# Splitting TensorE's side pieces and moving the norm's turns in a state-space phase

**Profiler page.** One profiled execution on the slowest core, in us unless ns is written; L12 is line 12 of the kernel. 1 busy time (PEld: TensorE's weight loads), 2 busy tenths in 40 slices (PEclk: granted clock), 3 DMA queues, 4 the chain that ended last, 5 costly groups with the idle time before them and its releaser, 6 DMA issues. The chain is left out here.

```text
span 2195.7 us, 29224 instructions
## 1 busy us (share of the span) xinstructions
PE 1848.8 (84%) x8076; PEld 1236.8 (56%) x8076; DVE 1612.8 (73%) x3598; ACT 1250.5 (57%) x2280; POOL 1192.5 (54%) x1040
## 2 busy tenths in 40 slices
PE   7799999977899999677787888668888699968888
PEld 4677777755677777233342433336665365656666
DVE  5757677753666766489899899978888455656887
ACT  5457666642666766576565765426665433415665
POOL 1336556541455656377887878835555123433555
PEclk9779999969999999899999999889998699978999
DMA  6023333300332333111111121202221000002223
GB/s 162 1 77 108 110 97 107 115 12 10 103 109 101 105 109 99 39 59 68 58 68 58 58 68 68 67 30 83 84 85 40 1 1 0 1 1 70 81 82 116
DMA packets 82950, 148.82 MB, mean 68 GB/s; under 512 B 14983, under 2 KB 22404, under 8 KB 82820
## 3 DMA queue, kind: packets, MB, share of 16 engines
q1 hardware_dynamic: 82820, 147.32, 21.0%
HBM read 143.60 MB, written 3.67 MB: 67 GB/s over the span
## 5 line engine op out<-in xcount | busy, mean ns | idle before, releaser
L892 POOL TENSOR_TENSOR mlp_hl<-mlp_h,mlp_hh 128x512 fp32r<-128x512 f32 x416 | 536.2, 1291 | 431.6 <-ACT mlp_hh L838 415.8
L838 ACT ACTIVATE mlp_hh<-mlp_h 128x512 fp32r<-128x512 f32 x416 | 261.5, 629 | 237.6 <-PE bank L910 114.8
L908 PE MATMUL bank<-mlp_xh,f_hi 128*128 128x512 f32 x800 | 334.6, 418 | 40.8 <-DVE mlp_h L772 18.8
L1762 POOL TENSOR_TENSOR ssm_dbu<-ssm_du,ssm_bs 128x512 f32<-128x512 f32 x256 | 317.7, 1271 | 62.5 <-DVE ssm_st L1665 31.9
L760 DVE SCALAR_TENSOR_TENSOR bank<-bank,bu_sb,mlp_sil 128x512 f32<-128x512 f32 x256 | 193.6, 756 | 171.0 <-ACT mlp_sil L850 164.5
L910 PE MATMUL bank<-mlp_xh,f_lo 128*128 128x512 f32 x800 | 319.1, 399 | 0.0
L909 PE MATMUL bank<-mlp_xl,f_hi 128*128 128x512 f32 x800 | 318.4, 398 | 0.0
L772 DVE TENSOR_TENSOR mlp_h<-bank,mlp_wb 128x512 f32<-128x512 f32 x384 | 265.5, 691 | 24.3 <-DVE bank L760 7.1
L1964 PE MATMUL bank<-ssm_sc,ident 128*128 128x512 f32 x512 | 271.1, 656 | 1.0 <-DVE ssm_sc L1677 1.0
L1864 ACT ACTIVATE bank<-ssm_delta,ssm_negA 128x512 f32<-128x512 f32 x256 | 171.2, 688 | 137.7 <-DVE ssm_st L1665 136.5
L908 PEld LDWEIGHTS bank<-mlp_xh,f_hi 128*128 128x128 f32 x800 | 153.2, 192 | 93.4 <-DVE mlp_h L772 29.1
(11 more groups left out here) (427 smaller groups left out, 3409.5 us busy)
## 6 DMA issues: line engine op xcount, KB each, us to landing
mlp_wb<-mlp_rows SPq DMA_DIRECT2D x512, 128.0 KB, 2.9
ssm_bs<-ssm_rows SPq DMA_DIRECT2D x64, 512.0 KB, 3.5
mlp_wb<-mlp_rows SPq DMA_DIRECT2D x128, 256.0 KB, 3.1
X<-in_L_attn_a_x SPq DMA_DIRECT2D x4, 512.0 KB, 5.8
out<-X SPq DMA_DIRECT2D x8, 256.0 KB, 3.7
st<-in_L_ffn_w SPq DMA_DIRECT2D x3, 512.0 KB, 4.8
mlp_rows<-mlp_wT SPq DMA_DIRECT2D x16, 64.0 KB
ssm_cw<-in_L_attn_a_conv_w SPq DMA_DIRECT2D x1, 512.0 KB, 3.5
```

The lines of the kernel that those rows point to most:

```text
L838: nc.scalar.activation(D["hh"][:, b, :], D["h"][:, b, :], ACT.Copy).then_inc(m_hh, 1)
L892: nc.gpsimd.tensor_tensor(D["hl"][:, b, :], D["h"][:, b, :], D["hh"][:, b, :].bitcast(FP32), ALU.subtract).then_inc(m_hl, 1)
L908: nc.tensor.matmul(dst, weights(k, q, 0), hi, start=start, stop=False)
L1762: G.tensor_tensor(D["dbu"][:, u % DBU_RING, :], D["du"][:, c % 2, blk, :], D["bs"][:, g % 2, n % GROUP, :], ALU.mult).then_inc(s_dbu, 1)
```

**Starting point.**

- median of 3 runs: 2202.04 us (2196.39 to 2210.44)
- profiled execution, its own time: 2197.4 us
- its span: 2195.7 us
- busy: TensorE, VectorE, ScalarE, GpSimd: 1848.8, 1612.8, 1250.5, 1192.5 us
- mean granted TensorE clock: 0.927 of full
- state-space phase: about 922 to 1460 us of the span
- second wide layer: about 690 to 922 us of the span

**Task.**

```python
xn = x * rsqrt(mean(x * x) + EPS) * norm_scale        # after a layer norm of x
hidden, gate = split(xn @ in_w + in_b)
conv = silu(sum(conv_w[k] * pad(hidden)[:, k:k+T] for k in range(4)) + conv_b)
ts, Bm, Cm = split(conv @ xproj_w)                    # 64, 16, 16 columns
delta = softplus(ts @ dt_w + dt_b)
# for each time step; 256 channels, 16 states n
new = exp(A * d_t) * state + d_t * B_t * h_t
y   = (sum_n(new * C_t) + D * h_t) * silu(gate)
x   = x + ssm @ out_w + out_b
```

**Patch.** In the state-space phase the four taps of a convolution product are issued in two pieces of two taps, and the first three of these four pieces come two turns earlier than the old whole ones, the first in the last turn of the half before. The result product becomes four pieces of two token groups in turns 9 to 12, and VectorE adds its two halves in turns 12 and 13. The norm's pieces, with ScalarE's side pieces around them, stand in other turns: ScalarE's xn0 in turn 2 (7 before), the statistics in 1 and 5 (2 and 6), GpSimd's pow1 in 8 (7). In the wide layers (kind 0) stage 0 moves two slots later, and the pieces that open the state-space phase inside the last wide layer move by one to three slots. The same instructions are issued as before.

```diff
@@ -541,10 +541,10 @@
 
 
                 if kind == 0:
-                    dve = [{0: -5, 4: 7, 5: 8}, {0: 12, 4: 25, 5: 26}]
+                    dve = [{0: -3, 4: 7, 5: 8}, {0: 14, 4: 25, 5: 26}]
                     pe = [{1: 2, 3: 4, 7: 10}, {1: 20, 3: 22, 7: 28}]
-                    act = [{1: -3, 2: 3, 3: 5, 7: 10}, {1: 14, 2: 21, 3: 23, 7: 28}]
-                    pool = [{0: -5, 2: 4}, {0: 12, 2: 22}]
+                    act = [{1: -1, 2: 3, 3: 5, 7: 10}, {1: 17, 2: 21, 3: 23, 7: 28}]
+                    pool = [{0: -3, 2: 4}, {0: 14, 2: 22}]
                     self.finish_at, self.finish_odd_at = SLOTS0 + 1, 1
                 else:
                     dve = [{0: -8, 4: -2, 5: -1, 6: 0}, {0: 1, 4: 7, 5: 8, 6: 9}]
@@ -573,8 +573,8 @@
                 return 2 if self.shared(q) else (par * self.slots + q) % self.ring
 
 
-        SSM_AHEAD = {"vector": {12: "stats0", 16: "stats1"}, "gpsimd": {13: "pow0", 17: "pow1"},
-                     "scalar": {15: "xn0", 21: "norm0", 22: "xn1", 25: "norm1"}, "tensor": {20: "norm0", 24: "norm1"}}
+        SSM_AHEAD = {"vector": {14: "stats0", 19: "stats1"}, "gpsimd": {14: "pow0", 20: "pow1"},
+                     "scalar": {18: "xn0", 22: "norm0", 24: "xn1", 28: "norm1"}, "tensor": {21: "norm0", 27: "norm1"}}
 
         def mlp_order(m, lane, fori, prep, parts, back, late, finish):
 
@@ -1525,19 +1525,20 @@
 
 
         SSM_AT = {
-            "tensor": [("c0", 1), ("c1", 2), ("g", 3), ("ts", 6), ("bc", 7), ("dt", 8), ("result", 10), ("norm", 13)],
-            "scalar": [("c0", 2), ("c1", 3), ("g", 5), ("silu", 6), ("ts", 7), ("xn0", 7), ("bc", 8), ("dt", 9),
+            "tensor": [("c0a", -1), ("c0b", 0), ("c1a", 1), ("c1b", 2), ("g", 3), ("ts", 6), ("bc", 7), ("dt", 8),
+                       ("result0", 9), ("result1", 10), ("result2", 11), ("result3", 12), ("norm", 13)],
+            "scalar": [("c0", 1), ("xn0", 2), ("c1", 3), ("g", 4), ("silu", 5), ("ts", 7), ("bc", 8), ("dt", 9),
                        ("exp", 10), ("ln", 11), ("mid", 11), ("xn1", 12), ("norm", 14)],
-            "vector": [("stats0", 2), ("stats1", 6), ("w", 11), ("result", 13)],
-            "gpsimd": [("y0", 1), ("y1", 2), ("pow0", 3), ("bias", 5), ("pow1", 7), ("rest", 9),
+            "vector": [("stats0", 1), ("stats1", 5), ("w", 11), ("result0", 12), ("result1", 13)],
+            "gpsimd": [("y0", 1), ("y1", 2), ("pow0", 3), ("bias", 5), ("pow1", 8), ("rest", 9),
                        ("low", 12), ("sum", 12), ("delta", 13), ("du", 14)]}
         SSM_FIRST = {
-            "tensor": ("c0", "c1", "g", "ts", "bc", "dt"),
+            "tensor": ("c0a", "c0b", "c1a", "c1b", "g", "ts", "bc", "dt"),
             "scalar": ("c0", "c1", "silu0", "g", "silu1", "neg", "ts", "bc", "dt", "exp", "ln"),
             "vector": ("low", "w", "du"),
             "gpsimd": ()}
         LN_PIECES = ("stats0", "stats1", "pow0", "pow1", "xn0", "xn1", "norm")
-        DONE_PIECES = ("result", "bias")
+        DONE_PIECES = ("result0", "result1", "result2", "result3", "bias")
 
 
         OPEN_AT = {"vector": {1: (0,), 9: (4,)}, "gpsimd": {2: (0,), 7: (2,)}, "scalar": {4: (1,), 6: (2,)}, "tensor": {5: (1,), 8: (3,)}}
@@ -1558,6 +1559,9 @@
 
             for what in SSM_FIRST[lane]:
                 prep(what, 0)
+            for what, at in SSM_AT[lane]:
+                if at < 0:
+                    prep(what, 1)
             for n in range(ahead):
                 front(0, n)
             for c in range(HALVES_S):
@@ -1571,8 +1575,8 @@
                     back(c, q)
                     if lane != "gpsimd":
                         for what, at in SSM_AT[lane]:
-                            if at == q:
-                                at_turn(piece, what, c)
+                            if at % SSM_N == q:
+                                at_turn(piece, what, c + (at < 0))
                     if c == HALVES_S - 1 and q in OPEN_AT[lane]:
                         opening(*OPEN_AT[lane][q])
 
@@ -1638,13 +1642,13 @@
                     e.wait_ge(s_exp, c + 1)
                     V.scalar_tensor_tensor(D["ez"][:, :, :], D["uz"][:, :, :], 1.0, D["ez"][:, :, :],
                                            ALU.subtract, ALU.subtract).then_inc(s_w, 1)
-                elif what == "result":
+                elif what[:-1] == "result":
+                    k = int(what[-1])
                     e.wait_ge(s_pb, c + 1)
-                    for k in range(2):
-                        e.wait_ge(s_out, c * 2 + k + 1)
-                        at = slice(c * SPB + k * SUP, c * SPB + (k + 1) * SUP)
-                        V.tensor_tensor(X[:, at, :], X[:, at, :], result_banks(c)[k][:, :].rearrange("p (k c) -> p k c", k=SUP),
-                                        ALU.add).then_inc(s_oadd, 1)
+                    e.wait_ge(s_out, c * 2 + k + 1)
+                    at = slice(c * SPB + k * SUP, c * SPB + (k + 1) * SUP)
+                    V.tensor_tensor(X[:, at, :], X[:, at, :], result_banks(c)[k][:, :].rearrange("p (k c) -> p k c", k=SUP),
+                                    ALU.add).then_inc(s_oadd, 1)
 
             def finish(c):
                 e.wait_ge(s_acc, (c + 1) * UNITS)
@@ -1688,7 +1692,8 @@
             ssm_order("vector", prep, 0, nothing, back, opened)
             finish(HALVES_S - 1)
             opening(5, 6)
-            prep("result", NB - 1)
+            prep("result0", NB - 1)
+            prep("result1", NB - 1)
 
         def ssm_pool(e, ln0, opening, ahead=None):
             D = ssm
@@ -1902,28 +1907,39 @@
                         last.then_inc(xn_turned, 1)
                         e.sem_inc(s_prod, 1)
                     return
-                if what == "result":
+                if what[:-1] == "result":
                     e.wait_ge(s_y3, c * 4 + 4)
                     e.wait_ge(s_oadd, c * 2)
                     e.wait_ge(s_evac, product(2 * c + 3, "dt1") + 1 if c < NB - 1 else product(2 * c + 1, "dt1") + 1)
-                    for k in range(2):
-                        for t in range(SUP):
-                            s = k * SUP + t
-                            for blk in range(2):
-                                ins = T.matmul(result_banks(c)[k][:, t * C:(t + 1) * C],
-                                               D["yb"][:, blk, :].rearrange("p (j s) -> p s j", s=SPB)[:, s, :],
-                                               ssm_out_w[:, blk, :], start=(blk == 0), stop=(blk == 1))
+                    k, part = divmod(int(what[-1]), 2)
+                    for t in (2 * part, 2 * part + 1):
+                        for blk in range(2):
+                            ins = T.matmul(result_banks(c)[k][:, t * C:(t + 1) * C],
+                                           D["yb"][:, blk, :].rearrange("p (j s) -> p s j", s=SPB)[:, k * SUP + t, :],
+                                           ssm_out_w[:, blk, :], start=(blk == 0), stop=(blk == 1))
+                    if part:
                         ins.then_inc(s_out, 1)
                     return
                 def xT(tap):
                     return D["xT"][:, c % 2 * W + tap:(c % 2 + 1) * W + tap]
 
-                if what == "c0" and c == 0:
+                if what == "c0a" and c == 0:
                     e.wait_ge(s_const, 1)
-                if what == "c0" and c % 2 == 0:
+                if what == "c0a" and c % 2 == 0:
                     e.wait_ge(s_evac, turned(c // 2, 1) + 1)
                 if what == "dt":
                     e.wait_ge(s_evac, product(c, "ts") + 1)
+                if what[0] == "c":
+
+                    k, second = int(what[1]), what[2] == "b"
+                    at = product(c, what[:2])
+                    if not second:
+                        e.wait_ge(s_evac, at - 1)
+                    for tap in ((2, 3) if second else (0, 1)):
+                        last = T.matmul(PROD[k][:, :], ssm_cw[:, tap, k * P:(k + 1) * P], xT(tap), start=(tap == 0), stop=(tap == SSM_K - 1))
+                    if second:
+                        last.then_inc(s_prod, 1)
+                    return
                 for blk in range(2):
                     name = what if what in PRODUCTS else what + str(blk)
                     if name == what and blk:
@@ -1932,11 +1948,6 @@
                     e.wait_ge(s_evac, at - 1)
                     if what == "g":
                         last = T.matmul(PROD[blk][:, :], ssm_in_w[:, (2 + blk) * P:(3 + blk) * P], xT(SSM_K - 1), start=True, stop=True)
-                    elif what in ("c0", "c1"):
-                        k = int(what[1])
-                        for tap in range(SSM_K):
-                            last = T.matmul(PROD[k][:, :], ssm_cw[:, tap, k * P:(k + 1) * P], xT(tap),
-                                            start=(tap == 0), stop=(tap == SSM_K - 1))
                     elif what == "ts":
                         e.wait_ge(s_silu, c * 2 + 1)
                         for k in range(2):
@@ -1968,7 +1979,8 @@
```

(3 more changed lines are left out.)

**Estimate beforehand.** The prediction took VectorE to set the pace in the state-space phase (busy 496 of 538 us); 21 us of its idle time should go, 2 us come back and 1 us be won in the wide layers, giving 2182 us, range 2168 to 2200 us.

**Effect.** Change in run time: +1.1%.

The change made the kernel slower. The median is 2225.88 us (2223.43 to 2230.21, 4 runs) against 2199.22 us (2194.87 to 2210.44, 4 runs) of the kernel before; the ratio is 1.0113, with a 95% interval of 1.0070 to 1.0157. In later runs, side by side on one chip, the same two kernels took 2219.82 us (10 runs) and 2203.45 us (25 runs), ratio 1.0059, interval 1.0030 to 1.0088.

What follows compares the result with a forecast made beforehand.

Steps and rivals of the forecast that it cites:

- The step that failed: Wide layers: TensorE busy 201 of 232 us, VectorE 144, so moving 1.6 us of statistics gains 0 to 3 us, 1 taken.
- the gaps before the scan: State-space phase: VectorE's gap of about 3.4 us before a scan should go in three pairs of halves, 10 us.
- those before the product with C: State-space phase: VectorE's result gap shrinks from 2.7 to 0.7 us three times, 6 us; perhaps 5 of another 8 us go.
- The new stalls there: State-space phase: a new small stall at the more crowded turns may take 2 us back.
- The rival: State-space phase: TensorE falls behind, C broadcasts come 0.6 us late, 38 us lost, about 2219 us; slower by over 1%: 0.05.

Runs made afterwards that it cites:

- the state-space part alone: The change with the wide layers' slots and the opening pieces left as in the kernel before: 2185.85 us against 2214.01 us of the kernel before, ratio 0.9901.

**Why the prediction was wrong.**

The forecast was 2182 us, 20 us below the kernel before; the change took 2225.88 us against 2199.22 us, 26.7 us more.

**The main cause.** In every pair of groups of a wide layer, ScalarE's normalised tile for the next odd group (1.63 us) was moved to the last slot, where it stands in front of ScalarE's copy of the finished result bank. TensorE, which sets the pace there (busy 262 of 281 us in the second wide layer), waits 2.92 us for that copy before the next group's first down product. Of this wait 1.38 us are left when the tile stands behind the copy: they come from VectorE's statistics, which cost TensorE 1.40 us in the kernel before too, at another slot. At the long gap or just behind it the granted clock was halved for 3.4 us, at five of six places (11 of 12 with a second profile). With the tile put behind the copy in the changed kernel, the two wide layers took 551.4 us and not 564.6 (both profiled on the same chip), and the median fell by 17.1 us, from 2219.82 to 2202.74 us; the kernel before took 2203.45 us there. With the tile alone moved in the kernel before, its two wide layers took 564.9 us and not 554.6, and the median rose from 2203.45 to 2211.11 us. There it added a second gap of 1.5 us for each pair of groups, and the clock held.

**The step that failed.** The prediction gave the wide layers 0 to 3 us of gain, from TensorE's busy share and VectorE's slack: it priced the 1.6 us of statistics that move on VectorE. The diff moved ScalarE's piece as well, by two and three slots, and what stands next to it in ScalarE's order was not looked at. The layers lost 8.8 us between the first two profiles (554.6 to 563.4 us). For the second layer's 5.7 us, 3.6 us are TensorE's busy time (262.1 to 265.6 us for the same products, at a clock of 0.97 and not 0.99) and 2.1 us are its idle time. The statistics' own move, with the tile out of the way, is worth 3.2 us in these layers, just above that forecast; what it does to the rest of the kernel is not settled.

**The gaps in the state-space phase: right in sum, not in parts.** The forecast was that about 21 of the 30.7 us in which VectorE idles without a named releaser would go. They fell to 9.1 us, 21.6 us less. But the gaps before the scan, forecast to shrink by 10 us, shrank by 5.4 (14.5 to 9.1 us), and those before the product with C, forecast to shrink by 11 us, went altogether, 16.2 us. That the sum came out is partly luck.

**The new stalls there were put at 2 us and cost 18.8.** Of the 21.6 us only 2.6 us arrived in the phase (541.9 to 539.3 us). VectorE's small instruction L445 rose from 3.5 to 12.8 us over seven executions, 9.3 us, since its new turn falls where GpSimd works without a pause: the three long ones, 3.48 to 3.68 us, each ended within 0.03 us of the end of a run of three GpSimd instructions. VectorE's wait for ScalarE's exp rose from 1.8 to 11.3 us, 9.5 us. Together they are 18.8 us, and 21.6 - 18.8 = 2.8 us, close to what is seen; smaller items nearly cancel, the largest being 3.4 us won on VectorE's 128x1024 product. A second profile of the change has the same 9.1, 11.3 and 12.8 us. VectorE sets the pace here, so both count in full. The trace shows what ScalarE did ahead of the late exp: in three cases the silu piece with two loads of a function table, 1.28 us each (4.7 us of waits), in four the logarithm, again with two loads (4.5 us), in four the pieces for delta (2.1 us). Of these the change moved only silu, by one turn; why the others' waits appear was not tried.

**The rival was the wrong one.** The strongest way to be slower was said to be TensorE falling behind in thirteen of sixteen turns, so that the broadcast of C comes late, 38 us in all. The product with C waits for nothing of that kind any more: its 16.2 us of gaps without a releaser are gone, and the only waits left there are 0.8 us behind its own scan.

**What the rest of the 27 us is.** On the one chip on which both kernels ran again the loss is 16.4 us by the medians, and putting the tile behind the copy took all of it back. By stages, the wide layers lost 10.0 us there (554.6 to 564.6), their two openings 2.4 and 3.5 us (48.5 to 50.9 and 49.4 to 52.9 us), and the state-space phase won 3.0 us (542.2 to 539.2), 12.9 us in sum. The openings are as short as before when the tile is made one slot later (48.8 and 49.6 us), and also when it alone is moved (48.0 and 48.5 us), so they take both moves, the tile's and the statistics'. In the first two profiles these stages give 8.8 + 5.0 - 2.6 = 11.2 of 29.9 us. Most of the remainder lies in phases whose code didn't change, 9.0 us in the recurrent phase itself (101.7 to 110.7 us) and 12.9 us in the mLSTM phase. There TensorE is less densely filled and its clock changes between 1.2 and 2.4 GHz at other places in each execution: the unchanged kernel, profiled twice, took 101.7 and 109.0 us for the one and 367.6 and 374.1 us for the other, and 25 executions of it on one chip went from 2188.75 to 2215.83 us. Whether the moved statistics also make the mLSTM phase longer, as all four profiles with them suggest (377.0 us and more, against 374.1 us and less in the four without), is open. Open too is why the state-space part alone gained 1.0% (2185.85 against 2214.01 us) when its own phase is only 4 us shorter. That it comes near the gain that the prediction forecast is luck, since its phase didn't bring it.

**What to carry to other kernels.**

A piece of work that is moved by a slot or two has to be priced on its own engine's order: what does it now stand in front of, who waits for that, and does the new wait join one that is there already. A copy that frees a bank for the engine that sets the pace comes first, and what the next stage needs comes behind it; here one number was worth 17 us. And a gap closed on the pacing engine only counts if the turn into which the small pieces go leaves them alone: a 0.17 us instruction cost 3.67 us beside a busy GpSimd.

**What the runs showed of the hardware.**

- TensorE's granted clock fell to half beside some gaps in the densely filled wide layers. Over all eight profiles this happened at 20 of 22 gaps of 2.84 to 3.03 us and at all four of 2.4 us, and at none of 43 gaps of 1.0 to 1.5 us. The half-clock stretch began between 1 us ahead of the gap's end and 1.6 us behind it, and lasted 3.4 us in all but one case (6.8 us). So such a gap cost more than its own length, and two gaps of 1.4 us, 7 us apart, did not.
- VectorE's tensor_scalar on 128x4 values stood 3.67 us behind three GpSimd tensor_tensor instructions in a row, and wasn't let in between them; the same happened at two more places (3.68 and 3.48 us). At a fourth it was let in after one (1.15 us), although the next followed at once. The 128x1024 scalar_tensor_tensor L1639 took 2.35 to 2.36 us in the three of its seven places before at which GpSimd was working, and 1.22 us in the others and in all seven after. Here the duration of such an instruction is a reading of its neighbour, not of itself.
- Two executions of the same kernel differed by 6.3 us in a stage of 152 us and by 6.5 us in one of 368 us, with TensorE's busy time up by 7.4 and 6.9 us at a lower clock, while the kernel's wide layers and state-space phase repeated within 0.3 us. For the changed kernel, with its long gaps, the first wide layer repeated only within 1.3 us. Stages compared one by one tell a change from such drift where the whole time doesn't.
